# Two of eight clamps of each quantised piece are made by GpSimd instead of VectorE

### What does this kernel compute?

```python
gi = jnp.sum(jnp.abs(x)[..., None] <= thresholds, axis=-1)
idx = jnp.minimum(gi, G - 1)
d, zp = deltas[idx], zero_points[idx]
x_quant = jnp.clip(jnp.round(x / d) + zp, 0, N_LEVELS - 1)
x_dequant = (x_quant - zp) * d
return jnp.where(gi == G, jnp.float32(0), x_dequant)
```

### What does the change do?

For levels 3 and 6 GpSimd clamps in place, right behind its own pass over the level, and counts on a semaphore of its own; VectorE's pick of these levels waits for that. The other six clamps stay on VectorE. The clamp is the same instruction with the same operands.

```diff
+        pool_clamped = sem("pool_clamped")
...
+        POOL_CLAMPED = (3, 6)
+        DVE_CLAMPED = [v for v in range(LV) if v not in POOL_CLAMPED]
...
                     pool.tensor_scalar(level[v], level[v], -ROUND, delta[:, v:v + 1], ALU.add, ALU.mult).then_inc(pooled_done, 1)
+                    if v in POOL_CLAMPED:
+                        pool.wait_ge(pooled_done, n * LV + v + 1)
+                        pool.tensor_scalar(level[v], level[v], ends[:, 0, v:v + 1], ends[:, 1, v:v + 1], ALU.max, ALU.min).then_inc(pool_clamped, 1)
...
                     dve.wait_ge(m3_done, j + 1)
-                    dve.wait_ge(clamped, n * LV + v + 1)
+                    if v in POOL_CLAMPED:
+                        dve.wait_ge(pool_clamped, n * len(POOL_CLAMPED) + POOL_CLAMPED.index(v) + 1)
+                    else:
+                        dve.wait_ge(clamped, n * len(DVE_CLAMPED) + DVE_CLAMPED.index(v) + 1)
...
                 for v in range(first, end):
-                    if v < LV:
+                    if v in DVE_CLAMPED:
                         clamp(n, v)
```

### What does the profiler show before the change?

How to read it: one execution, slowest core, us unless ns; L and a number is a source line. 1 busy time by engine, 2 the same in 40 slices (tenths; PEclk the granted TensorE clock), 3 DMA queues, 4 the chain that set the end, 5 groups by cost and what they waited for, 6 DMA issues and landing times. The chain is left out here.

```text
span 341.4 us, 4430 instructions
## 1 busy us (share of the span) xinstructions
PE 288.2 (84%) x1328; PEld 166.0 (49%) x1328; DVE 256.0 (75%) x1070; ACT 115.7 (34%) x265; POOL 51.3 (15%) x88
## 2 busy tenths in 40 slices
PE   1793999989988969996297999997869999988795
PEld 1351555544548527553297474343726444454452
DVE  1038700698854399999998888999999979779646
ACT  1010032244231572511460000003649747356600
POOL 8000000000000000000000000003645717291000
PEclk9997899659987999999598999999898999999999
DMA  5922920000000000000000000000000000174006
GB/s 176 280 68 84 413 82 0 0 2 1 1 0 0 3 0 0 3 0 1 0 1 2 0 0 4 0 0 0 0 1 2 1 0 0 28 234 112 3 0 246
DMA packets 7976, 14.91 MB, mean 44 GB/s; under 512 B 3096, under 2 KB 3240, under 8 KB 7568
## 3 DMA queue, kind: packets, MB, share of 16 engines
q1 hardware_dynamic: 6432, 11.84, 10.0%
q0 software_dynamic: 1232, 2.78, 3.1%
q10 hardware_dynamic: 288, 0.01, 0.0%
HBM read 9.38 MB, written 2.10 MB: 34 GB/s over the span
## 5 line engine op out<-in xcount | busy, mean ns | idle before, releaser
L1082 DVE RECIPROCAL sk_r<-sk_s 128x16 f32<-128x16 f32 x196 | 41.7, 237 | 2.1
L1078 DVE TENSOR_REDUCE sk_s<-Pm 128x16 f32<-128x64 f32 x196 | 41.5, 235 | 2.1
L1086 DVE TENSOR_TENSOR Pm<-Pm,sk_r 128x64 f32<-128x64 f32 x196 | 38.3, 220 | 2.2
L357 POOL TENSOR_SCALAR w_base<-c,d_inv 128x512 f32<-128x512 f32 x4 | 3.1, 770 | 224.3 <-DVE c L1173 224.3
L374 PE MATMUL bank<-w_ffn,w_base 128*128 128x512 f32 (+1 forms) x96 | 31.6, 488 | 2.7 <-ACT fold_base L752 2.7
L437 PE MATMUL bank<-w,X 128*128 128x512 f32 x64 | 30.5, 604 | 0.0
L573 PE MATMUL bank<-X,fold_base 128*128 128x512 f32 x64 | 28.9, 594 | 0.4 <-DVE lg L1158 0.4
L544 PE MATMUL bank<-fold_base,X 128*128 128x512 f32 x64 | 28.6, 594 | 0.4 <-DVE lg L1158 0.4
L1105 DVE SCALAR_TENSOR_TENSOR mixed<-c,H,mixed 128x128 f32<-128x128 f32 x96 | 26.3, 340 | 0.0
L374 PEld LDWEIGHTS bank<-w_ffn,w_base 128*128 128x128 f32 x96 | 15.8, 191 | 18.4 <-issue 14.8
L799 ACT ACTIVATE bank<-l,thr_up 128x512 f32<-128x512 f32 x28 | 18.8, 681 | 9.3 <-DVE l L1189 8.9
(11 more groups left out here) (215 smaller groups left out, 499.4 us busy)
## 6 DMA issues: line engine op xcount, KB each, us to landing
w_ffn<-in_w_ffn SPq DMA_DIRECT2D x1, 2304.0 KB, 11.4
X<-in_x SPq DMA_DIRECT2D x2, 1024.0 KB, 10.9
out_x<-c SPq DMA_DIRECT2D x8, 256.0 KB, 2.1
w<-in_w POOLq DMA_DIRECT2D x1, 1024.0 KB, 8.8
w_base<-in_w_base SPq DMA_DIRECT2D x1, 1024.0 KB, 4.8
mixed<-w_base SPq DMA_DIRECT2D x16, 64.0 KB, 2.7
mixed<-w_base POOLq DMA_DIRECT2D x16, 64.0 KB, 2.4
w_gate<-in_w_gate SPq DMA_DIRECT2D x2, 272.0 KB, 10.5
```

The source lines that it names most:

```text
L357: pool.tensor_scalar(level[v], X3[:, n % C, toks[n // C]], d_inv[:, v:v + 1], ROUND, ALU.mult, ALU.add).then_inc(pool_scaled, 1)
L1078: dve.tensor_reduce(sk_s[:, g], src, X_AXIS, ALU.add).then_inc(sk_step[g], 1)
L1082: dve.reciprocal(sk_r[:, g], sk_s[:, g]).then_inc(sk_step[g], 1)
L1086: dve.tensor_tensor(Pm[:, g], Pm[:, g], sk_r[:, g].unsqueeze(2 if by_col else 3).broadcast_to([P, T, NS, NS]), ALU.mult).then_inc(sk_step[ ...
```

### How fast was the old version?

| | before |
|---|---|
| median of three runs | 343.38 us (342.39 to 346.74) |
| the profiled execution | 343.17 us |
| its span | 341.4 us |
| TensorE matmul busy | 288.2 us (84%) |
| VectorE busy | 256.0 us (75%) |
| ScalarE busy | 115.7 us (34%) |
| GpSimd busy | 51.3 us (15%) |

### What happened to the run time?

Run time went up by 1.0%.

The change made the kernel slower: 346.76 us (median of 20 runs, 344.43 to 351.31) against 343.11 us for the kernel before (20 runs, 340.84 to 347.05). The ratio is 1.0104, with a 95% interval of 1.0076 to 1.0132. That is about 3.6 us, which is within 2%. Every ratio here leaves out executions that took over 1.5% longer than the fastest of their kernel, so it can differ a little from the quotient of the two medians beside it.

A forecast was written before the change was run, and what follows sets the result against it. The kernel's end was taken to hang on TensorE's two waits for VectorE, behind pieces 0 and 1. Savings of 0.4 us at the first and 0.3 at the second sum to 0.7 us: 342.7 us, range 341.4 to 344.4.

The forecast's parts named there:

- What bounds the kernel here: TensorE waits for VectorE behind pieces 0 and 1, 2.73 and 0.39 us; savings in pieces 2 and 3 fall into slack.
- The price of a clamp on GpSimd: GpSimd's added clamps of levels 3 and 6 were taken to cost about its other passes' 0.69 to 0.9 us.
- a way to end slower: A dearer GpSimd clamp delays the picks of levels 3 and 6, routing product about 1 us later: 344.4 us.
- The saving on VectorE: Two fewer clamps ahead of the routing product, 0.45 us each, give 0.9 us before deductions; piece 1 shortens the same way.
- The term for ScalarE's masks: ScalarE needs 1.22 us per level against VectorE's 1.07, so late picks wait for masks: about 0.2 us off the saving.
- The limit of 0.39 us at the second wait: At the wait for the first score at most 0.39 us can be had, as TensorE is busy until then.
- Collisions with GpSimd: GpSimd's clamp of level 3 pushes one more VectorE clamp into running beside GpSimd, 0.87 instead of 0.54 us: 0.3 us off.

### Why was the prediction wrong?

The prediction was 342.7 us, slightly faster than before; the kernel took 346.76. In what follows, "the two stretches" are the time from VectorE's first update of layer 2 (near 235 us) to the end of TensorE's wait for the routing product, and from there to the end of its wait for the first score. The four pieces are 0 to 3, and the eight levels of a piece 0 to 7.

- **What bounds the kernel here: right.** It said that TensorE waits at two places for VectorE, behind pieces 0 and 1, and that what pieces 2 and 3 do later falls into slack. After the change both waits were longer (4.15 and 1.46 us instead of 2.73 and 0.39), and from the second on the kernel took 75.98 us instead of 75.94, although VectorE waited for GpSimd twice in piece 3 as well (1.93 and 1.14 us).
- **The price of a clamp on GpSimd: wrong, and the main cause of the result.** The prediction took it at the 0.69 to 0.9 us of GpSimd's other passes over the same tile. Those add and multiply; the clamp takes the larger and the smaller of two numbers, and took 2.06 to 2.35 us. With add and multiply in the very same place and with the same operands it took 0.79 and 0.93 us at the median, and the 3.84 us lost in the two stretches fell to 0.43. With fixed bounds instead of the table's it still took 1.96 and 2.08 us. The prediction named a dearer clamp as a way to end slower, but put the time then at 344.4 us, one microsecond over the kernel before, when the loss was 3.6.
- **How the long pass reaches the end: not foreseen.** The prediction looked at levels 3 and 6, whose picks would wait. The profile puts no wait down to the added clamps. GpSimd works through its program in order, and the level behind the clamp was the late one: VectorE waited 1.13 us for level 7 in piece 0 and again in piece 1, and then clamped it in 0.92 us instead of 0.53. With level 6 alone on GpSimd the two stretches were 2.97 us longer than before; with level 3 alone, 1.06 us, nearly all of it in piece 1, where GpSimd's next passes now fell beside VectorE's first three clamps and slowed them.
- **The saving on VectorE: too large, by its step from duration to saving.** The prediction took 0.45 us per clamp, 0.9 in a piece, less 0.2 for ScalarE's masks: 0.7 us before collisions. It took the time that a clamp holds VectorE for the time that goes when the clamp goes. With both clamps left out altogether the two stretches were shorter by 0.31 and 0.36 us. The program makes a pick wait until the one before it has landed, so two picks in a row stand 0.84 us apart, where pick, clamp and pick took 1.07: a clamp taken out gives 0.23 us. The term for ScalarE's masks isn't borne out: the pick that stood closest behind its mask came 0.02 us late. The limit of 0.39 us at the second wait was held by luck, and not for the reason given, that TensorE is busy until then: with both clamps left out TensorE's granted clock from 250 to 265 us was 1.00 instead of 0.89, four of its products took 1.98 us instead of 3.06, and it was done early and waited 1.70 us.
- **Collisions with GpSimd: mis-sized.** The forecast was one more slowed clamp, 0.3 us, ahead of the first wait, and the same in piece 1. With GpSimd adding and multiplying in place of the clamp, in passes of 0.8 to 0.9 us, one slowed clamp (0.29 us) and a slowed instruction of the routing (0.20) came ahead of the first wait, and two slowed clamps (0.29 and 0.32) ahead of the second: 1.10 us in the two stretches, more than the 0.67 us that the saving is worth. So the change would have brought nothing even at the price that the prediction assumed; that kernel's ratio to the kernel before was 1.0045 (1.0008 to 1.0083).

The Trainium skill, GPSIMD Engine Reference, section 4.1 ("Engine selection"), says that elementwise work with one input runs on GpSimd at roughly line rate. The traces agree for add and multiply, 0.69 us on GpSimd beside 0.54 us for a clamp on VectorE; for max and min they do not, with 2.06 us against 0.54, and the measurement decides.

### What carries over to other kernels?

A pass on GpSimd is priced by a row with the same operations, not by one with the same shape: here max and min cost three times what add and multiply cost over the same tile. Work that is inserted in an engine which feeds others level by level delays what stands behind it first, so look for the consumer of the next item and not only for that of the moved one. An engine that is busy for 15% of the span can be nearly full where it is needed (after the change GpSimd was busy for 19% of the span, but for 13.6 of the 15 us from 265 us on); count its passes, and the collisions they make with the engine that is to be relieved, in that stretch.

### What did the runs show of the hardware that was not expected?

**Max and min on GpSimd.** Over 128x512 f32: 2.06 to 2.45 us with per-partition bounds, 1.91 to 2.21 with fixed ones, 0.77 to 1.16 for add and multiply with per-partition scalars.

**What a GpSimd pass blocks.** A clamp of VectorE that starts during a short GpSimd pass ends about 0.28 us behind that pass, unless it would end later than that by its usual 0.53 us. In the kernel after, level 7's clamp starts at 265.83, GpSimd's pass ends at 265.79 + 0.68 = 266.47, the clamp at 266.75. The long clamp is different. This is the timeline of both engines in piece 0 of the kernel after:

```profile
240.30 2.07 POOL L367 TENSOR_SCALAR w_base<-w_base,ends 128x512 f32<-128x512 f32 x1
240.79 0.55 DVE L1187 TENSOR_SCALAR l<-w_base,ends 128x512 f32<-128x512 f32 x1
...
241.26 0.53 DVE L1187 TENSOR_SCALAR w_base<-w_base,ends 128x512 f32<-128x512 f32 x1
...
241.71 0.93 DVE L1187 TENSOR_SCALAR w_base<-w_base,ends 128x512 f32<-128x512 f32 x1
```

VectorE's first two clamps, started 0.49 and 0.96 us into the long pass, ran at full speed (0.55 and 0.53 us) inside it; only the third, started 1.41 us into it, was held up, until 242.64, which is 0.27 us behind GpSimd's end at 242.37. The kernel where GpSimd clamps level 3 alone shows the same in piece 0. In piece 1 a clamp started 1.51 us into the long pass (257.62, against 256.11) and was held up too. The Trainium skill, SBUF — State Buffer, section "SBUF: two separate sides", says of the port pair shared by the two engines that, when VectorE's instruction needs it too (in a mode that uses two ports, or with two inputs in SBUF), whichever starts first "gets the pair for the whole instruction; the other fully blocks". That fits the short pass above and not the start of the long one. Why the start of the long pass blocks nothing is not shown.

**TensorE's clock behind a wait.** The same eight score matmuls took 3.70 us behind a wait of 0.39, 1.46, 1.70 and, with level 6 alone on GpSimd, 2.17 us. In the kernel where GpSimd clamps to two fixed numbers they came behind a wait of 2.78 us:

```profile
270.85 6.73 PE L550 MATMUL bank<-fold_base,X 128*128 128x512 f32 x8 [2.78 <-DVE lg L1164]
```

```profile
265.00:280.00 15.00, 12.22 (x43) 6.74 (x42) 11.93 (x20) 9.40 (x17) 13.64 (x15) 0.77 0.00 1
280.00:300.00 20.00, 20.00 (x50) 8.95 (x49) 13.15 (x24) 10.74 (x18) 11.27 (x11) 1.00 0.00 0
```

The mean granted clock of that stretch was 0.77, part of it at the lower of the two levels (1.2 GHz of 2.4), and 1.00 in the next; the 3.03 us more are most of the 3.61 us by which this kernel was longer than the kernel before from the first score matmul to the end. That kernel was run once. At the first wait the clock also fell, in the kernel after to a mean of 0.78 from 250 to 265 us, but there it cost nothing: TensorE still finished 1.46 us ahead of the score it needed. With both clamps left out the first wait was 2.42 us, and the mean of that stretch was 1.00; in the kernel before, with a wait of 2.73 us, it was 0.89.
